# Gathers from unit 12 on, the output row copied behind both exps, and one pipeline over all groups of heads

## The edit

Three things change. GpSimd's wait for the stored rows of the experts and the first gather stand at unit 12, where before they stood ahead of unit 0; one gather goes with each unit from there. ScalarE copies a finished chunk's output behind both exps of the next chunk's first unit, where before it stood between them. The four groups' units form one sequence: the last unit of a group is weighed behind the first scores of the next group, and the last chunk's output of a group is copied behind the exps of the next group's first unit.

```diff
+GATHER_FROM = 12
 ...
             cut_maxima(0, NC - 1)
-            ffn.pool(pool)
             for n, (g, c, j) in enumerate(ALL_UNITS):
-                if n < 2 * NT:
-                    fin.gather(pool, route, slot_y, n)
+                if n == GATHER_FROM:
+                    ffn.pool(pool)
+                if 0 <= n - GATHER_FROM < 2 * NT:
+                    fin.gather(pool, route, slot_y, n - GATHER_FROM)
                 for k in range(*SHARE[n]):
 ...
-            def exps(g, last=False):
-                for q, (c, j) in enumerate(UNITS):
-                    if last and q in GATE_AT:
-                        fin.act(act, GATE_AT[q])
-                    if last and q == NU - 1:
-                        evacuate(g, NC - 1, 0, CW // 2, psM[:, 1, :])
-                    first, w = unit_columns(c, j)
-                    for p in range(2):
-                        act.wait_ge(s_mm, g * NPAIR + 2 * q + p + 1)
-                        if p == 0 and q >= 2:
-
-
-                            act.wait_ge(o_mm, g * NU + q - 1)
-                        nc.scalar.activation(probs[:, q % 2, 2 * p:2 * p + 2, 0:w], psS[:, 2 * p:2 * p + 2, 0:w],
-                                             ACT.Exp, scale=SCALE).then_inc(s_exp, 1)
-                        if p == 0 and j == 0 and c > 0:
-                            evacuate(g, c - 1)
-                evacuate(g, NC - 1, CW // 2 if last else 0)
+            def exps(n, g, c, j):
+
+                q = n % NU
+                if g == NG - 1 and q in GATE_AT:
+                    fin.act(act, GATE_AT[q])
+                if n == len(ALL_UNITS) - 1:
+                    evacuate(g, NC - 1, 0, CW // 2, psM[:, 1, :])
+                first, w = unit_columns(c, j)
+                for p in range(2):
+                    act.wait_ge(s_mm, 2 * n + p + 1)
+                    if p == 0 and n >= 2:
+                        act.wait_ge(o_mm, n - 1)
+                    nc.scalar.activation(probs[:, q % 2, 2 * p:2 * p + 2, 0:w], psS[:, 2 * p:2 * p + 2, 0:w],
+                                         ACT.Exp, scale=SCALE).then_inc(s_exp, 1)
+                if j == 0 and n:
+                    evacuate(*((g, c - 1) if c else (g - 1, NC - 1)))
 ...
-            for g in range(NG):
-                exps(g, last=g == NG - 1)
+            for n, (g, c, j) in enumerate(ALL_UNITS):
+                exps(n, g, c, j)
+            evacuate(NG - 1, NC - 1, CW // 2)
 ...
             def scores(g, q, p):
                 c, j = UNITS[q]
                 first, w = unit_columns(c, j)
-                if q >= 1:
+                if g or q:
 
                     pe.wait_ge(s_exp, g * NPAIR + 2 * q + p - 1)
 ...
                     if q:
                         weigh(g, q - 1, last and q > UNIT_AT[(NC - 1, 0)])
+                    elif g:
+                        weigh(g - 1, NU - 1)
                     for n in range(cuts[2], cuts[3]):
                         max_item(n)
                 if last:
                     fin.spread(pe, 3, psM, o_row)
-                weigh(g, NU - 1, last)
+                    weigh(g, NU - 1, last)
```

## The program it belongs to

```python
xn = _layernorm(x, axis=-1)                        # x: (1, 2048, 128)

# attention
Q, K, V = einsum('bsm,qhkm->qbhsk', xn, w_qkv)     # 16 heads, d_k = 8
scores = einsum('bhsk,bhtk->bhst', Q, K) / sqrt(8)
probs = softmax(where(causal, scores, -inf))
s = einsum('bsd,md->bsm', concat_heads(einsum('bhst,bhtk->bhsk', probs, V)), w_o)

# experts: E = 8, F = 512, top two with weights wte from phi_routing
for e in range(E):
    h = silu(xn @ w1[e].T) * (xn @ w3[e].T)
    ffn = ffn + wte[:, e:e + 1] * (h @ w2[e].T)

return x + s * silu(ffn)
```

## Baseline

| | before |
|---|---|
| time, median of 3 | 671.9 us (669.55 to 678.86) |
| profiled execution | 676.16 us, its span 674.4 us |
| TensorE matmul busy | 615.6 us (91%) |
| VectorE busy | 476.8 us (71%) |
| ScalarE busy | 363.6 us (54%) |
| GpSimd busy | 141.0 us (21%) |
| mean granted TensorE clock | 0.925 |
| chain that ended last | TensorE 75%, VectorE 6%, GpSimd 5%, ScalarE 4% |

### Its profile

How to read it: one execution, slowest core, us unless ns; L and a number is a source line. 1 busy time by engine, 2 the same in 40 slices (tenths; PEclk the granted TensorE clock), 3 DMA queues, 4 the chain that set the end, 5 groups by cost and what they waited for, 6 DMA issues and landing times.

```text
span 674.4 us, 10894 instructions
## 1 busy us (share of the span) xinstructions
PE 615.6 (91%) x3859; PEld 282.2 (42%) x3859; DVE 476.8 (71%) x1194; ACT 363.6 (54%) x503; POOL 141.0 (21%) x204
## 2 busy tenths in 40 slices
PE   4939969999999888699999999999999999999996
PEld 2612126777777752223334333224333324332343
DVE  7589957566656316268887787887878888776674
ACT  2510323434434466256766766766766666777763
POOL 5347794000000002706110000000000003330110
PEclk9755568999999999579999999999999999999998
DMA  7469510111111132201111010102000000202011
GB/s 233 150 209 298 162 31 20 41 33 40 40 36 36 32 110 97 66 24 48 57 35 66 31 37 1 52 19 67 20 18 3 18 0 25 47 1 55 1 33 31
DMA packets 38333, 39.22 MB, mean 58 GB/s; under 512 B 4314, under 2 KB 31130, under 8 KB 38090
## 3 DMA queue, kind: packets, MB, share of 16 engines
q1 hardware_dynamic: 29498, 27.78, 13.5%
q10 hardware_dynamic: 6736, 6.56, 3.2%
q0 software_dynamic: 2048, 4.20, 2.1%
HBM read 23.58 MB, written 14.84 MB: 57 GB/s over the span
## 4 chain that ended last, share of the span: by engine, by line
PE 75%; DVE 6%; POOL 5%; issue 4%; ACT 4%; DMA 3%; SPq 2%; DVEq 0%; POOLq 0%; ACTq 0%
PE psO L766 18%; PE psM L726 16%; PE psS L744 16%; PE psO L1151 6%; POOL slot_x L994 4%; PE psS L1108 4%; ACT probs L560 3%; PE psS L1109 3%; PE psS L1110 3%; PE psM L1138 2%; DVE junk L641 2%; PE psS L747 2%; DMA slot_y<-ff_y 2%; POOL W L1247 1%; PE psM L681 1%
## 5 line engine op out<-in xcount | busy, mean ns | idle before, releaser
L560 ACT ACTIVATE probs<-psS 128x1024 f32<-128x1024 f32 (+3 forms) x320 | 269.9, 895 | 136.1 <-PE psS L744 76.0
L638 DVE TENSOR_REDUCE mpart<-psM 128x1 f32<-128x512 f32 x384 | 245.5, 685 | 43.4 <-PE psM L726 42.4
L726 PE MATMUL psM<-K,Q 72*128 72x512 bf16 (+3 forms) x640 | 215.7, 382 | 16.1 <-DVE mpart L641 8.6
L744 PE MATMUL psS<-Q,K 75*128 75x512 bf16 (+3 forms) x640 | 176.9, 354 | 8.0 <-ACT probs L560 7.1
L766 PE MATMUL psO<-probs,VA 128*16 128x512 f32 (+3 forms) x1280 | 144.9, 525 | 0.0
L641 DVE CUSTOM_DVE_ANT_0 junk<-psM,causal 128x128 bf16<-128x128 f32 (+3 forms) x256 | 113.3, 487 | 38.2 <-PE psM L726 37.1
L726 PEld LDWEIGHTS psM<-K,Q 72*128 72x128 bf16 x640 | 56.7, 99 | 181.3 <-DVE mpart L638 81.8
L744 PEld LDWEIGHTS psS<-Q,K 75*128 75x128 bf16 x640 | 60.6, 99 | 68.9 <-ACT probs L560 26.3
L1192 ACT ACTIVATE probs<-psS 128x512 f32<-128x512 f32 x39 | 23.4, 599 | 74.2 <-PE psS L1110 74.2
L450 POOL CAST msplit<-mfull 128x16 bf16<-128x16 f32 x16 | 3.2, 200 | 252.4 <-DVE mfull L647 252.4
L1165 DVE TENSOR_TENSOR ff_xT_low<-psO,ff_xT 128x128 fp32r<-128x128 f32 x39 | 11.4, 292 | 58.1 <-ACT ff_xT L1196 58.1
(11 more groups left out here) (160 smaller groups left out, 519.4 us busy)
## 6 DMA issues: line engine op xcount, KB each, us to landing
K<-kparts SPq DMA_DIRECT2D x16, 288.0 KB
Q<-qparts SPq DMA_DIRECT2D x16, 288.0 KB
attn_raw<-xnT SPq DMA_DIRECT2D x12, 256.0 KB, 2.2
slot_x<-zeros SPq DMA_DIRECT2D x1, 2496.0 KB, 12.6
ff_xg<-slot_x SPq DMA_DIRECT2D x39, 64.0 KB, 1.9
slot_y<-ff_y SPq DMA_DIRECT2D x39, 64.0 KB, 1.5
W<-w1T ACTq DMA_DIRECT2D x1, 2048.0 KB, 17.3
W<-w3T ACTq DMA_DIRECT2D x1, 2048.0 KB, 12.3
```

The source lines that it names most:

```text
L560: nc.scalar.activation(probs[:, q % 2, 2 * p:2 * p + 2, 0:w], psS[:, 2 * p:2 * p + 2, 0:w], ACT.Exp, scale=SCALE).then_inc(s_exp, 1)
L638: nc.vector.tensor_reduce(out=mpart[:, h, i, c:c + 1], in_=bank, axis=AX.X, op=ALU.max).then_inc(m_red, 1)
L726: nc.tensor.matmul(bank[:, 0:w], Q[b][0:SK, i // TC, h, i % TC * P:(i % TC + 1) * P], K[b][0:SK, c, h, 0:w], start=True, stop=True).then_i ...
L744: last = nc.tensor.matmul(psS[:, h, 0:w], K[b][0:SKM, j // TC, h, j % TC * P:(j % TC + 1) * P], Q[b][0:SKM, c, h, first:CW], start=True, s ...
```

## On the chip

Run time went down by 3.1%.

| | before | after |
|---|---|---|
| time, median | 671.21 us (669.55 to 678.86) | 651.08 us (649.72 to 652.15) |
| ratio, 95% interval | | 0.9688 (0.9617 to 0.9758) |
| span of the profiled execution | 674.4 us | 650.4 us |
| mean granted TensorE clock | 0.925 | 0.940 |
| TensorE matmul busy | 615.6 us (91%) | 604.7 us (93%) |

A forecast was written before the change was run, and what follows sets the result against it. TensorE was taken to set the pace, nearly without gaps except in two kinds of place. Terms 8.8 + 7 + 6 + 1 = 22.8, rounded down to 22, took 671.9 to 650 us; range 643 to 658 us.

The forecast's parts named there:

- The cut can run near 263 us and the 8.8 us go: Near 268 us: with gathers from unit 12, GpSimd cuts group 1's first maxima four microseconds early; TensorE's 8.80 us stand goes.
- The clock stays up without that idle time, worth 7 us: Behind that stand: without the idle, TensorE's granted clock was expected not to fall to 0.50; 7 us taken.
- The forecast's upper bound of 9.1: Behind the stand: 18.2 us of work at half clock are at most 9.1 us too long.
- The gathers cost nothing in their new place: From unit 12: five gathers fit before the next cut, the rest stand behind it while GpSimd idles; no cost.
- The late copy, 0.5 us at each of 12 chunk changes, 6 us: First unit of a chunk: copying behind both exps saves 0.5 us at each of 12 chunk changes, 6 us.
- the one of 0.60 us on which the forecast rested: One chunk change before: scores behind the second exp stand 0.60 us for ScalarE's copy between its two exps.
- The group changes, 1 us: Three group changes no longer drain the pipeline: about 0.7 us each, 2 us, partly the same gaps; counted 1.
- The way to slower, that the weighing waits for the late copy and the cuts move back: Copy waits at 15 changes, 9 us; clock drops elsewhere; gathers delay later cuts 8.8 us: 681 us; slower, chance 0.02.

## Looking back

### Why the prediction was right: the wait behind the gathers, its clock and the chunk changes

The main cause of the gain is the place of the indirect DMAs in GpSimd's program order. Before, the wait for the experts' last rows and eight gathers stood ahead of GpSimd's cut of the maxima of group 1's first chunk (which TensorE then turns), TensorE stood 8.80 us for that cut, and it then worked at the half clock (0.50) until about 296 us. With only the gathers moved to unit 12 the kernel took 660.06 us for 674.61 before, ratio 0.9766 (0.9721 to 0.9811): 15.8 of the 21.0 us that the full change's ratio of 0.9688 gives for the same 674.61. Of the two things ahead of the cut, the gathers are what TensorE stood for: the wait for the rows was over at 265.26 us, and a cut there would, by an estimate from the 1.23 us between the cut and the turn, have been ready at 266.5, before TensorE stopped at 267.55. The gathers bring the clock down only by way of that stand: in the kernel with the gathers from unit 12 alone, five of them run from 264.13 us on, and the clock stays at 1.00 from 260 to 300 us.

The second cause is the copy of the output row behind both exps: with all of the change but this copy the kernel took 659.29 us, with all of it 651.08. Point by point, each with what was forecast:

- *The cut can run near 263 us and the 8.8 us go.* It ran at 261.87, and the turn on TensorE had no idle time before it. The Trainium skill, PSUM — Partial Sum Buffer, section Engine vs sequencer instructions, says that GpSimd's queue, like ScalarE's and VectorE's, is strictly first in, first out; by that rule the trace agrees, as the cut of before started at 275.12, at the end of the eighth gather (274.17 + 0.95), with its input ready at 262.90.
- *The clock stays up without that idle time, worth 7 us.* It stayed at 1.00. From the turn to the next cut, the distance went from 26.18 us to 17.66 with the gathers moved alone: 8.5 us in the profiled execution, so the term was 1.5 too small for it. The forecast's upper bound of 9.1 was too low as well: it left out the 1.45 us between the turn and 277.8 us, which also ran at 0.50. But the clock isn't a fixed price. With only the groups in one sequence, a stand of 7.79 us cost 1.6 us on this stretch (19.26 to 17.66), and with three gathers ahead of the cut, a stand of 3.14 us cost 2.3 (20.00). The forecast was made from one execution and gave the clock one value; the timed ratio of the gathers alone, 15.8 us, sits between 8.8 + 1.6 and 8.8 + 8.5.
- *The gathers cost nothing in their new place.* Five stood ahead of the next cut, which then still waited 12.34 us for VectorE. The ten later stretches between cuts take 306.51 us with or without the gathers moved.
- *The late copy, 0.5 us at each of 12 chunk changes, 6 us.* It took 4.25 us off ten stretches that hold nine chunk changes, 0.47 each, and 0.59 us off the stretch ahead of them (17.66 to 17.07): 4.8 us for ten of the twelve, so the term was a little large. Over the ten stretches the waits of TensorE's scores for exps fell from 4.1 us to none; at the last chunk change they remain (1.1 us before, 0.8 after). The kernel without this part alone took 659.29 us, ratio 0.9776, against 0.9688 for all of it. The later copy was hidden, as the bank was free before the weighing came for it: 352.99 us, and 353.66. In the kernel with the gathers alone moved, the nine stands for exps are 0.29 to 0.66 us long, 4.1 us together, so nearly all of them was gained; the one of 0.60 us on which the forecast rested was among the longer. At that change, the first of group 1, VectorE's maxima are next in line: 0.24 us of wait for them came up, and 0.37 us of its stretch were gained (46.66 to 46.29 with the late copy alone).
- *The group changes, 1 us.* 0.55 us in the trace for three, and nothing that the times resolve: the kernel with all but this part took 652.35 us, ratio 0.9679 (0.9611 to 0.9747). Alone it is worth nothing or less (ratio 0.999; 1.49 us longer over the ten stretches), since with the copy between the exps the second exp waits behind it for a weighing that now stands behind the next group's scores. This term was twice too large, and the prediction didn't see that it depends on the late copy.
- *The way to slower, that the weighing waits for the late copy and the cuts move back.* Neither was seen. None of the ten stretches between cuts grew by more than 0.01 us, and no weighing waited for a copy.

The forecast's total was closer than its terms. In the traces the four terms measure 8.8, 8.5, 4.8 and 0.55 us, 22.7 together, where the forecast had 8.8, 7, 6 and 1, or 22.8: the clock's term was too small, the two others too large, and that these misses cancel is luck.

The two traces add up like this: 1.03 us ahead of the first cut (262.90, when its input was ready, to 261.87), 18.05 from there to the second (39.63 to 21.58: 8.80 of stand, some 8.6 of clock, 0.6 of copy), 4.80 over the ten stretches and 0.12 behind the last cut make the 24.0 between the spans. The medians differ by 20.1 us only, as the profiled execution of the kernel before (676.16 us) was 5.0 us over its median. A longer spell at half clock may be why: the executions of the kernel before lie between 669.34 us at a mean granted clock of 0.931 and 679.18 us at 0.914. It isn't shown, as the timed executions have no trace. Nor was it tried whether the 1.03 us ahead belong to the change: that start lies between 260.59 and 265.21 us in the four kernels without a stand.

### What to carry to other kernels

An engine's program order is a queue for everybody who waits for it: find who stands behind a long wait and a train of DMA issues on the quiet engine (GpSimd was 21% busy), and put work whose result is wanted 300 us later behind work that TensorE wants in four. When an engine in the middle of a pipeline has two things to do, give it first the one that the next engine stands for, and look where the freed time stops: of the 0.60 us at the first chunk change of a group, VectorE took 0.24 back. Judge such parts one by one on a base without the large stand, for with it in place the late copy alone measured 11.4 us by its ratio, while the trace shows 4.25 us for it over the ten stretches.

### What the runs showed of the hardware

How long the half clock lasts behind a stand was not what I had expected. In the profiled executions:

| stand of TensorE | its end | half clock until about | us from the end of the stand |
|---|---|---|---|
| 8.80 (before) | 276.35 | 296 | 20 |
| 9.95 (late copy alone) | 277.24 | 297 | 20 |
| 7.79 (one sequence alone) | 277.54 | 281 | 4 |
| 3.14 (gathers from unit 5) | 270.99 | 276 | 5 |

The same matmuls followed in all four, nearly back to back, so the length does not follow from TensorE's work alone; what sets it stays open here. The times point the same way: six executions of the kernel with the late copy alone fell into four of 663.87 to 664.93 us at a mean granted clock of 0.931 and two of 672.49 and 672.68 us at 0.922 and 0.915. The Trainium skill, TensorE: Matmul & The Clock Gate, section Why this matters for your kernels, says to leave TensorE no long idle gaps between bursts of matmuls, as one brings it back to the lower clock; the trace agrees, down to the 3.14 us of the last row. The same page, section What's actually happening, calls the number of matmuls at the lower clock variable between runs of one kernel; the two groups of times above agree with that, while the 4 and the 20 us are of different kernels. The chunk changes' stands of 0.3 to 0.7 us left the clock at 1.00 from 300 to 600 us. But a long stand isn't needed for a fall: with the change's copy alone put back, the clock fell earlier, at 254 to 255 us, where TensorE had stood 0.34 and 0.68 us for exps within 2 us, and it was 0.50 for the next 2 us (window and length, busy time of PE, PEld, DVE, ACT and POOL, clock, DMA share, GB/s):

```profile
252.00:253.00 1.00, 0.66 (x10) 0.24 (x10) 0.00 (x0) 1.00 (x2) 0.00 (x0) 1.00 0.34 119
253.00:254.00 1.00, 0.55 (x4) 0.20 (x2) 0.47 (x4) 1.00 (x2) 0.00 (x0) 1.00 0.23 90
254.00:255.00 1.00, 0.77 (x3) 0.30 (x4) 0.04 (x2) 1.00 (x2) 0.00 (x0) 0.68 0.38 131
255.00:256.00 1.00, 1.00 (x7) 0.27 (x9) 0.51 (x4) 0.88 (x2) 0.00 (x0) 0.50 0.37 127
256.00:257.00 1.00, 1.00 (x8) 0.00 (x0) 0.00 (x0) 0.23 (x1) 0.00 (x0) 0.50 0.45 168
```

This kernel's first cut was also the latest of the four without a long stand, at 265.21 us.
